# Five tiles of each sample by 32-row matmuls in four row groups, in five turns

## The chip, the cores and the metric

The kernel runs on one core of one Trainium2 chip. Times are microseconds (us) of that core for one execution of the whole program. Engines: PE is TensorE (PEld its weight loads), DVE VectorE, ACT ScalarE, POOL GpSimd, SP SyncE.

## The reference

The input x has 16 samples of 16 channels of 512 x 512 float32. Each sample is normalised over groups of two channels, convolved with a 3 x 3 kernel of its own, and added to x:

```
def conv(x):
    pooled = x.mean(axis=(2, 3))
    routing = softmax(pooled @ fc_w.T + fc_b, axis=1)      # three experts
    kernels = einsum('bn,noihw->boihw', routing, w_experts)
    xp = pad(x, 1 row and column on each side, mode='reflect')
    return one convolution 16 -> 16 channels per sample(xp, kernels) + bias
out = x + conv(group_norm(x, groups=8, eps=1e-5))
```

## The kernel before, in words

**Tiles.** A tile holds eight rows of all 16 channels of a sample: 128 partitions (channel, row) by 512 columns. It gives six output rows, and the first and last row of the image besides, so that a sample is 85 tiles, in 17 groups of five (`GROUP`). All 16 samples are 1360 tiles. A matrix of 128 x 128 for each of the three column shifts (`KW`) holds the sample's kernel, its scale and the added x. Float32 data are split in a high and a low float32r part, so one column shift is three matmuls: w_hi with x_hi, w_lo with x_hi, w_hi with x_lo (L324). A tile is nine matmuls of 512 columns into one PSUM bank, `acc[:, i, :]`, i being the tile's place in its group; their weights are loaded anew for each matmul.

**Per tile.** ACT makes `x_hi` from the ring of loaded tiles (`high`, L359), DVE `x_lo` (`low`, L436), POOL copies the two reflected end columns of both (`ends`, L273), and PE may start (semaphore `ends_ready`, two for each tile). When PE is done (`conv_done`), ACT writes the bank with the bias into `results` (`result`, L368; semaphore `y_ready`), and SP stores it (L207). `x_hi`, `x_lo`, `acc` and `results` have five places. On ACT the `result` of a tile in place i comes ahead of the `high` of the next group's tile in place i; that `high` overwrites what the tile's matmuls read.

**Loads.** The ring `tiles` holds 18 groups, a sample and one group. SP issues a tile's load (L189) when the low part of the tile that it replaces is made (`lo_ready`), and behind it, in one order, the store of the previous group's tile in that place. DVE also takes the statistics of the following sample (`tile_stats`, L443) between the low parts.

**Sample boundary.** DVE's order for the last group of a sample and the first of the next is written out in `boundary` (L541): the statistics are joined (L458 to L478), PE sums them over partitions in small matmuls (L304, L305, L309, L313), the experts are mixed and split in three weight parts (`weight_parts`, L508, the last of which waits until all of the old sample's matmuls are done), and then come `first_low(2)`, two statistics, `first_low(3)`, one statistic, `first_low(4)`. POOL stores the image's first row (L261) after the ends of group 1's tile in place 0; before ACT makes group 2's first tile, it waits for that store.

**PE.** `conv` (L315) waits for this tile's ends, for the bank to be emptied (`y_ready`), in a sample's first tile also for one weight part per column shift (L323), and then issues nine matmuls. `sample` (L332) runs group 0, a loop over groups 1 to 15, and group 16 with the next sample's small matmuls between. All the kernel's convolution matmuls have line L325.

Of the kernel before, what the change touches and what calls it, by code (L numbers as in the profile page):

```python
# [25 lines left out]
GROUP = 5  # L26
# [3 lines left out]
KW = 3  # L30


def conv_kernel(nc, x, expert_rows, bias, fc_wT, fc_b, constants, selections, out):
    B, C, H, W = x.shape
    E = fc_wT.shape[1]
    TILES = (H - 2) // STEP
# [7 lines left out]
    with ExitStack() as ctx:  # L44
        def sb(name, shape, dt=F32):
            return ctx.enter_context(nc.sbuf_tensor(name, shape, dt))

        def sem(name):
            return ctx.enter_context(nc.semaphore(name))
# [4 lines left out]
        x_hi = sb("x_hi", [P, GROUP, W + 2], F32R)  # L54
        x_lo = sb("x_lo", [P, GROUP, W + 2], F32R)
# [3 lines left out]
        w_hi = sb("w_hi", [P, KW, P], F32R)  # L59
        w_lo = sb("w_lo", [P, KW, P], F32R)  # L60
# [45 lines left out]
        acc = ctx.enter_context(nc.psum_tensor("acc", [P, GROUP, W], F32))  # L106
# [15 lines left out]
        def band_columns(j):  # L122
            return acc[:, j // PER_BANK, (j % PER_BANK) * COLS:(j % PER_BANK + 1) * COLS]
# [28 lines left out]
        weights_ready = sem("weights_ready")  # L152
# [3 lines left out]
        lo_ready = sem("lo_ready")  # L156
        ends_ready = sem("ends_ready")
        conv_done = sem("conv_done")
        y_ready = sem("y_ready")

        held_before = [0]
# [41 lines left out]
        @block.sync  # L203
        def _(sp):
            def store(g, dst, i):
                sp.wait_ge(y_ready, g * GROUP + i + 1)  # L206
                sp.dma_start(dram_rows(out, dst + i * STEP + 1, STEP), results[0:INNER, i]).then_inc(y_stored[i], 16)  # L207

            first_loads(sp, range(0, GROUP, 2))

            for i in range(GROUP):
                sp.wait_ge(x_loaded[i], 16 * GROUPS)
                load(sp, GROUPS * GROUP * W, C * H, i)

            def turn(g, stores=True):

                at, src = ring_start(sp, g), first_row(sp, g + RING_GROUPS, "load_at")
                if stores:
                    dst = first_row(sp, g - 1, "store_at")
                loaded = held(sp, "loaded_count", (g + RING_GROUPS) * 16, 16 * ALL_GROUPS)  # L220
                for i in range(GROUP):
                    sp.wait_ge(lo_ready, g * GROUP + i + 1)  # L222
                    sp.wait_ge(x_loaded[i], loaded)  # L223
                    load(sp, at, src, i)
                    if stores:
                        store(g - 1, dst, i)

            turn(0, stores=False)
            with sp.Fori(1, ALL_GROUPS - RING_GROUPS) as g:  # L229
                turn(g)  # L230
            with sp.Fori(ALL_GROUPS - RING_GROUPS - 1, ALL_GROUPS) as g:
                dst = first_row(sp, g, "store_at")
                for i in range(GROUP):
                    store(g, dst, i)
            for i in range(GROUP):
                sp.wait_ge(y_stored[i], 16 * ALL_GROUPS)
            sp.wait_ge(top_stored, 16 * B)
            sp.wait_ge(bottom_stored, 16 * B)
# [60 lines left out]
        @block.tensor  # L299
        def _(pe):  # L300
            def sum_means(s):

                pe.wait_ge(mean_summed, s + 1)
                pe.matmul(mean_sums[:, 0:1], group_w, mean_sum[:], start=True, stop=True)  # L304
                pe.matmul(mean_sums[:, 1:2], out_group_w, mean_sum[:], start=True, stop=True).then_inc(means_ready, 1)  # L305

            def sum_variance(s):
                pe.wait_ge(var_summed, s + 1)
                pe.matmul(variance, group_w, var_sum[:], start=True, stop=True).then_inc(variance_ready, 1)  # L309

            def sum_logits(s):
                pe.wait_ge(fc_in_ready, s + 1)
                pe.matmul(logit_sum, ones[:, :], fc_in[:, :], start=True, stop=True).then_inc(logits_summed, 1)  # L313

            def conv(s, j, i, fresh_banks=False, fresh_weights=False, last_of_sample=False):  # L315

                n = (s * GROUPS + j) * GROUP + i
                pe.wait_ge(ends_ready, 2 * (n + 1))
                if not fresh_banks:
                    pe.wait_ge(y_ready, n - GROUP + 1)  # L320
                for k in range(KW):
                    if fresh_weights:
                        pe.wait_ge(weights_ready, s * KW + k + 1)  # L323
                    for w, part in ((w_hi, x_hi), (w_lo, x_hi), (w_hi, x_lo)):  # L324
                        mm = pe.matmul(acc[:, i, :], w[:, k, :], part[:, i, k:k + W],  # L325
                                       start=k == 0 and w is w_hi and part is x_hi,
                                       stop=k == KW - 1 and part is x_lo)
                    if last_of_sample and k < KW - 1:
                        mm.then_inc(shift_done, 1)
                mm.then_inc(conv_done, 1)  # L330

            def sample(s, first=False, last=False):  # L332
                for i in range(GROUP):
                    conv(s, 0, i, fresh_banks=first, fresh_weights=i == 0)
                with pe.Fori(1, GROUPS - 1) as j:
                    for i in range(GROUP):
                        conv(s, j, i)
                for i in range(GROUP):
                    if not last and i < 3:
                        (sum_means, sum_variance, sum_logits)[i](s + 1)  # L340
                    conv(s, GROUPS - 1, i, last_of_sample=i == GROUP - 1)

            pe.wait_ge(taps_loaded, 16 * 3)
            for j in range(ROWS):
                pe.matmul(band_columns(j), select[:, j], taps, start=True, stop=True)  # L345
            pe.matmul(bias_sum, select[0:C, ROWS], bias_sb, start=True, stop=True).then_inc(bands_ready, 1)
            pe.wait_ge(setup_done, 1)
            sum_means(0)
            sum_variance(0)
            sum_logits(0)  # L350
            sample(0, first=True)
            with pe.Fori(1, B - 1) as s:
                sample(s)
            sample(B - 1, last=True)

        @block.scalar
# [337 lines left out]
```

## Time and profile before

| | |
|---|---|
| two runs | 2995.07 and 2996.09 us, median 2995.58 |
| span of the profiled execution | 2996.4 us |
| PE busy | 2882.7 us, 96% |
| DVE, ACT, POOL busy | 1994.3 (67%), 1774.9 (59%), 456.2 us (15%) |
| convolution matmuls (L325) | 3 x 4080, 394 to 397 ns each |
| results (L368), high (L359), low (L436) | 1360 each, 690, 714 and 742 ns |
| loads, stores | 1326 + 34 of 256 KB, 1360 of 192 KB |

The profile is of one execution, whose own time is this span to within a microsecond of the runs. Matmuls are pipelined: one takes some 0.4 us from start to end, but the next starts after some 0.23 us, so PE's busy time counts the overlap once. Times in the rows below are in us from the start of the span; in a row of the timeline the first number is the start and the second the duration, and brackets hold the idle time of the engine before it and who ended it.

### The profile page before, as it was taken

What the parts mean: (1) busy time and instruction counts of PE and PEld (TensorE: products, weight loads), DVE (VectorE), ACT (ScalarE), POOL (GpSimd) and SP (SyncE); (2) the same over time, 40 slices, a digit from 0 to 9 for tenths busy, and PEclk for the clock granted to TensorE, in tenths of its full rate; (3) what the DMA queues carried; (4) which work ended last, traced back from release to release, by engine and by line L of the source; (5) the groups of instructions that cost most, each with busy time, mean ns of one, the idle gap of its engine ahead of it and who ended that gap; (6) DMA issues with size and microseconds to landing.
All of it is one profiled execution on the core that took longest, in us unless ns stands there. A gap on an engine that the chain in (4) does not pass through costs nothing.

```text
span 2996.4 us, 63268 instructions
## 1 busy us (share of the span) xinstructions
PE 2882.7 (96%) x12386; PEld 2327.7 (78%) x12386; DVE 1994.3 (67%) x3260; ACT 1774.9 (59%) x2769; POOL 456.2 (15%) x2779
## 2 busy tenths in 40 slices
PE   0699999999999999999999999999999999999999
PEld 0588887878788787887878788787887878788887
DVE  6767667676766767667676676767667676676533
ACT  0466666666666666666666666666666656666665
POOL 0111111111111111111111111111111111111111
PEclk9999999999999999999999999999999999999999
DMA  9676777777777677777777777777777777777433
GB/s 256 192 221 211 220 220 211 220 211 219 218 211 220 210 220 212 219 220 211 220 212 219 220 212 220 211 219 212 220 219 214 216 214 217 219 214 220 145 95 93
DMA packets 349452, 625.71 MB, mean 209 GB/s; under 512 B 44176, under 2 KB 44192, under 8 KB 349440
## 3 DMA queue, kind: packets, MB, share of 16 engines
q1 hardware_dynamic: 343264, 615.16, 69.0%
q10 hardware_dynamic: 4896, 8.92, 1.1%
q0 software_dynamic: 1280, 1.50, 0.2%
q14 instruction: 8, 0.07, 0.0%
q8 instruction: 4, 0.07, 0.0%
HBM read 356.97 MB, written 268.44 MB: 209 GB/s over the span
## 4 chain that ended last, share of the span: by engine, by line
PE 79%; SPq 12%; issue 4%; DMA 3%; DVE 2%; ACT 0%; DVEq 0%; POOL 0%; POOLq 0%; ACTq 0%
PE acc L325 78%; SPq L207 5%; SPq L189 5%; DMA tiles<-x_dram 3%; DVE x_lo L436 1%; SPq L167 1%; DVE stats L443 1%; SPq L229 0%; SPq L206 0%; ACT x_hi L359 0%; SPq L222 0%; PE small L304 0%; PE small L305 0%; SPq L223 0%; ACT results L368 0%
## 5 line engine op out<-in xcount | busy, mean ns | idle before, releaser
L325 PE MATMUL acc<-x_hi,w_hi 128*128 128x512 f32 x4080 | 1616.2, 396 | 4.2 <-DVE w_lo L516 4.2
L325 PE MATMUL acc<-x_lo,w_hi 128*128 128x512 f32 x4080 | 1618.2, 397 | 0.0
L325 PE MATMUL acc<-x_hi,w_lo 128*128 128x512 f32 x4080 | 1609.1, 394 | 0.0
L368 ACT ACTIVATE results<-acc,numbers 128x512 f32<-128x512 f32 x1360 | 938.3, 690 | 1123.7 <-PE acc L325 1104.0
L443 DVE BATCH_NORM_STATS2 stats<-tiles (+2 forms) x1360 | 934.8, 692 | 685.8 <-DMA tiles<-x_dram 676.8
L436 DVE SCALAR_TENSOR_TENSOR x_lo<-tiles,numbers,x_hi 128x512 fp32r<-128x512 f32 x1360 | 1008.6, 742 | 262.9 <-ACT x_hi L359 160.9
L359 ACT ACTIVATE x_hi<-tiles,numbers 128x512 fp32r (+1 forms) x1360 | 970.3, 714 | 9.7 <-DVE numbers L470 9.7
L325 PEld LDWEIGHTS acc<-x_hi,w_lo 128*128 128x128 f32 x4080 | 770.8, 189 | 184.6
L325 PEld LDWEIGHTS acc<-x_hi,w_hi 128*128 128x128 f32 x4080 | 770.6, 189 | 182.9 <-issue 4.3
L325 PEld LDWEIGHTS acc<-x_lo,w_hi 128*128 128x128 f32 x4080 | 768.2, 188 | 181.7
L273 POOL CAST x_lo<-x_lo 128x2 fp32r<-128x2 f32 x1360 | 261.1, 192 | 2421.8 <-DVE x_lo L436 2421.8
L273 POOL CAST x_hi<-x_hi 128x2 fp32r<-128x2 f32 x1360 | 258.2, 190 | 0.0
L304 PE MATMUL small<-numbers,consts 128*128 128x1 f32 x32 | 6.3, 266 | 93.1 <-DVE numbers L462 93.1
L304 PEld LDWEIGHTS small<-numbers,consts 128*128 128x128 f32 x32 | 5.0, 195 | 99.7 <-issue 79.4
L359 ACT ACT_TABLE_LOAD x1 | 1.3, 1283 | 83.7 <-DMA tiles<-x_dram 83.7
L450 DVE BATCH_NORM_AGGREGATE numbers<-stats 128x2 f32<-128x480 f32 x16 | 37.0, 2314 | 0.0
L255 POOL TENSOR_TENSOR numbers<-numbers 128x1 f32<-128x1 f32 x16 | 9.0, 562 | 81.0 <-DVE numbers L482 81.0
L505 DVE SCALAR_TENSOR_TENSOR small<-bands,numbers,small 128x384 f32<-128x384 f32 x32 | 19.9, 623 | 1.1
L261 POOL DMA_DIRECT2D out_dram<-results x32 | 16.4, 512 | 23.1 <-ACT results L368 17.9
L515 DVE CAST w_hi<-small 128x128 fp32r<-128x128 f32 x48 | 14.0, 291 | 4.9 <-PE acc L325 1.1
L516 DVE TENSOR_TENSOR w_lo<-small,w_hi 128x128 fp32r<-128x128 f32 x48 | 14.0, 291 | 1.6
L345 PE MATMUL acc<-results 48*128 48x144 f32 x16 | 4.2, 454 | 9.1 <-DMA results<-bias_dram 9.1
(53 smaller groups left out, 127.5 us busy)
## 6 DMA issues: line engine op xcount, KB each, us to landing
tiles<-x_dram SPq DMA_DIRECT2D x1326, 256.0 KB, 4.0
out_dram<-results SPq DMA_DIRECT2D x1360, 192.0 KB, 3.5
tiles<-x_dram ACTq DMA_DIRECT2D x34, 256.0 KB, 5.0
out_dram<-results POOLq DMA_DIRECT2D x32, 32.0 KB, 3.3
results<-selections_dram POOLq DMA_DIRECT2D x1, 216.0 KB, 5.6
consts<-constants_dram POOLq DMA_DIRECT2D x1, 195.0 KB, 4.4
results<-expert_rows_dram POOLq DMA_DIRECT2D x1, 27.0 KB, 6.2
results<-bias_dram POOLq DMA_DIRECT2D x1, 0.1 KB, 6.4
```

The costliest lines, as they stand in the source:

```text
L167: eng.reg_mov(register, value)
L189: eng.dma_start(slot(at, i), dram_rows(x, src + i * STEP, ROWS)).then_inc(x_loaded[i], 16)
L207: sp.dma_start(dram_rows(out, dst + i * STEP + 1, STEP), results[0:INNER, i]).then_inc(y_stored[i], 16)
L261: pool.dma_start(dram_rows(out, dst + row, 1), results[partition:partition + C, t % GROUP]).then_inc(stored, 16)
L273: nc.gpsimd.tensor_copy(part[:, 0:W + 2:W + 1], part[:, 2:W:W - 3]).then_inc(ends_ready, 1)
L325: mm = pe.matmul(acc[:, i, :], w[:, k, :], part[:, i, k:k + W], start=k == 0 and w is w_hi and part is x_hi, stop=k == KW - 1 and part is ...
L359: act.activation(x_hi[:, i, 1:W + 1], slot(at, i), ACT.Identity, bias=neg_mean[:, bass.ds(s, 1)]).then_inc(hi_ready, 1)
L368: act.activation(results[:, i], acc[:, i, :], ACT.Identity, bias=out_bias[:, 0:1]).then_inc(y_ready, 1)
L436: dve.scalar_tensor_tensor(x_lo[:, i, 1:W + 1], slot(at, i), neg_mean[:, bass.ds(s, 1)], x_hi[:, i, 1:W + 1].bitcast(F32), ALU.add, ALU.su ...
L443: dve.bn_stats(stats[:, bass.ds(j * GROUP + i, 1), :].rearrange("p o k -> p (o k)"), slot(at, i)).then_inc(stats_done, 1)
L450: dve.bn_aggr(mean_var[:, 0, :], stats[:, 0:EARLY, :]).then_inc(aggregated, 1)
L505: link(dve.scalar_tensor_tensor(w_full[:], bands[:, e], mix[:, e:e + 1], w_full[:], ALU.mult, ALU.add), base)
```

## The change

A sample's first five tiles (group 0) are no longer five calls of `conv` but one `conv_by_quarters`. It waits once for the ends of all five tiles, for the last result of the old sample and for all three weight parts. Each matmul of 128 rows (partitions) is replaced by four of 32 rows, on partitions 0 to 31, 32 to 63, 64 to 95 and 96 to 127 (q = 0 to 3), which are the four row groups of the array. The four parts of a tile add up in its bank at different times: in turn t, row group q works on the tile in place (t - q) mod 5, so that in a turn the four row groups write four different banks. A turn is nine such quadruples (36 matmuls); five turns make 180 matmuls in place of 45. Between turns PE waits until the last matmul of each of the four row groups is done (`quarters_done`). All five tiles are announced to ACT together, by the last matmul. The other 80 tiles of a sample are computed as before.

```diff
+        quarters_done = sem("quarters_done")
...
+            def conv_by_quarters(s, fresh_banks=False):
+
+                n = s * TILES
+                pe.wait_ge(ends_ready, 2 * (n + GROUP))
+                if not fresh_banks:
+                    pe.wait_ge(y_ready, n)
+                pe.wait_ge(weights_ready, (s + 1) * KW)
+                touched = [0] * GROUP
+                for turn in range(GROUP):
+                    if turn:
+                        pe.wait_ge(quarters_done, s * (4 * (GROUP - 1)) + 4 * turn)
+                    for k in range(KW):
+                        for w, part in ((w_hi, x_hi), (w_lo, x_hi), (w_hi, x_lo)):
+                            last = k == KW - 1 and part is x_lo
+                            for q in range(4):
+                                i = (turn - q) % GROUP
+                                at = slice(q * 32, q * 32 + 32)
+                                mm = pe.matmul(acc[:, i, :], w[at, k, :], part[at, i, k:k + W],
+                                               start=touched[i] == 0, stop=touched[i] == 35)
+                                touched[i] += 1
+                                if last and turn < GROUP - 1:
+                                    mm.then_inc(quarters_done, 1)
+                mm.then_inc(conv_done, GROUP)
+
             def sample(s, first=False, last=False):
-                for i in range(GROUP):
-                    conv(s, 0, i, fresh_banks=first, fresh_weights=i == 0)
+                conv_by_quarters(s, fresh_banks=first)
```

## Rows read from the trace of the kernel before

**Rows 1.** The page, part 1: busy us, share of the span, instructions, by engine.

```profile
PE 2882.7 (96%) x12386; PEld 2327.7 (78%) x12386; DVE 1994.3 (67%) x3260; ACT 1774.9 (59%) x2769; POOL 456.2 (15%) x2779
```

**Rows 2.** Waits: who waited <- for whom: us in total, times, longest us.

```profile
PE small L304 <- DVE numbers L462: 93.1, 15, 79.3
...
PE acc L325 <- DVE w_lo L516: 4.2, 1, 4.2
...
ACT results L368 <- PE acc L325: 1104.0, 1339, 7.5
```

**Rows 3.** Chain of waits in order of time: start us, us, what, pieces.

```profile
277.63 170.22 PE acc L325 x729
```

**Rows 4.** Timeline: start us, us, engine, line, operation; PE's first matmul of sample 1.

```profile
283.89 0.40 PE L325 MATMUL acc<-x_hi,w_hi 128*128 128x512 f32 x1
```

**Rows 5.** Timeline, start of sample 1, DVE and POOL.

```profile
284.42 0.29 DVE L516 TENSOR_TENSOR w_lo<-small,w_hi 128x128 fp32r<-128x128 f32 x1
...
285.30 1.28 DVE L443 BATCH_NORM_STATS2 stats<-tiles 128x6 f32 x2
...
288.76 0.19 POOL L273 CAST x_hi<-x_hi 128x2 fp32r<-128x2 f32 x1
```

**Rows 6.** Timeline, end of sample 0, DVE, weight loads (PEld) and PE.

```profile
272.18 0.16 DVE L462 TENSOR_REDUCE numbers<-numbers 128x1 f32<-128x3 f32 x1
...
272.39 0.30 PEld L304 LDWEIGHTS small<-numbers,consts 128*128 128x128 f32 x2 [0.44 <-DVE numbers L462]
...
272.60 0.30 PEld L305 LDWEIGHTS small<-numbers,consts 128*128 128x128 f32 x2
...
272.86 0.48 PE L325 MATMUL acc<-x_hi,w_hi 128*128 128x512 f32 x1
...
273.17 0.39 PE L325 MATMUL acc<-x_hi,w_lo 128*128 128x512 f32 x1
```

**Rows 7.** Timeline, start of sample 14.

```profile
2632.78 0.40 PE L325 MATMUL acc<-x_hi,w_hi 128*128 128x512 f32 x1
...
2637.66 0.19 POOL L273 CAST x_hi<-x_hi 128x2 fp32r<-128x2 f32 x1
```

**Rows 8.** Timeline, start of sample 15, all engines.

```profile
2812.88 0.40 PE L325 MATMUL acc<-x_hi,w_hi 128*128 128x512 f32 x1
...
2815.84 0.71 ACT L359 ACTIVATE x_hi<-tiles,numbers 128x512 fp32r x1
...
2816.04 0.18 POOL L273 CAST x_hi<-x_hi 128x2 fp32r<-128x2 f32 x1
...
2816.69 0.76 DVE L436 SCALAR_TENSOR_TENSOR x_lo<-tiles,numbers,x_hi 128x512 fp32r<-128x512 f32 x1 [1.00 <-ACT x_hi L359]
...
2817.72 0.18 POOL L273 CAST x_hi<-x_hi 128x2 fp32r<-128x2 f32 x1
```

**Rows 9.** Timeline, PE at the start of sample 0.

```profile
101.89 0.76 PE L325 MATMUL acc<-x_hi,w_hi 128*128 128x512 f32 x1 [4.20 <-DVE w_lo L516]
...
107.02 0.39 PE L325 MATMUL acc<-x_hi,w_hi 128*128 128x512 f32 x1
```

**Rows 10.** Timeline, POOL at the start of sample 0.

```profile
105.91 0.18 POOL L273 CAST x_hi<-x_hi 128x2 fp32r<-128x2 f32 x1
```

**Rows 11.** Timeline, PE and ACT, end and start of a sample.

```profile
281.53 0.40 PE L325 MATMUL acc<-x_lo,w_hi 128*128 128x512 f32 x1
...
282.03 0.69 ACT L368 ACTIVATE results<-acc,numbers 128x512 f32<-128x512 f32 x1 [0.79 <-PE acc L325]
...
282.61 0.71 ACT L359 ACTIVATE x_hi<-tiles,numbers 128x512 fp32r x1
...
293.78 0.69 ACT L368 ACTIVATE results<-acc,numbers 128x512 f32<-128x512 f32 x1 [2.11 <-DMA out_dram<-results]
```

**Rows 12.** Source view of L346: operation, count: ns min/median/max, first and last start, forms.

```profile
L346 PEld LDWEIGHTS small<-results x2: 281/304/328, 13.2 to 13.4; 16*128 16x128 f32 x2
```

**Rows 13.** Timeline, L325's first weight load.

```profile
101.86 0.29 PEld L325 LDWEIGHTS acc<-x_hi,w_hi 128*128 128x128 f32 x1 [4.26 <-issue]
```

## The prediction, made before the changed kernel was built or run

> **What bounds the kernel now.** I read the busy times first, then the waits, then the timeline at the sample boundaries. PE is busy 96% of the span [rows 1]. In the waits PE waits for a data engine only while the kernel starts up: 93.1 us in all before L304, of which 79.3 is one wait, and 4.2 us once before L325; no wait of L325 is listed after that, while ACT waited 1104 us for PE [rows 2]. The chain of waits has runs of 729 matmuls (81 tiles of nine) in 170.22 us without a gap [rows 3]: **0.2335 us from one matmul to the next**, 2.10 us a tile. So PE sets the time, and a pause of PE is paid in full, because its 12,240 convolution matmuls follow each other at a pace that nothing else sets. 2% of this kernel is 60 us, about what a measurement can tell from no change.
>
> **What the change leaves alone.** It touches 80 of 1360 tiles (five in each of 16 samples). 45 matmuls of 128 rows become 45 "packs" of four 32-row matmuls. Each row group still has to stream 45 times 512 columns, so no arithmetic is saved: even with the four parts quite side by side a pack costs what a matmul costs now. The queues get no new instruction; only the moments move at which ends, loads and stores are released.
>
> **Part 1: the wait for all five tiles.** PE now starts tile 0 of a sample when tile 0 is ready; after the change it waits for the ends of tile 4. At the start of sample 1 the first matmul ran at 283.89 [rows 4]. DVE meanwhile makes the third weight part, then tiles 2, 3 and 4 with three statistics between them, and POOL's last cast for tile 4 ends at 288.76 + 0.19 = 288.95 [rows 5]. Neither is held up by PE after the old sample's last tile, so they don't move: the pause is 5.06 us, plus 0.05 us to wake PE (L462 ends at 272.18 + 0.16, L304 starts at 272.39 [rows 6]). I compared 14 such boundaries; all give 5.06 or 5.07, and the last is 2632.78 against 2637.66 + 0.19 [rows 7]. That is 14 x 5.11 = 71.5 us. The fifteenth has no statistics between: 2812.88 against 2816.04 + 0.18 [rows 8], 3.4 us. In sample 0 PE began at 101.89 [rows 9] and the last cast ends at 105.91 + 0.18 [rows 10]: 4.2 us. Together **79 us**, nearly certain. The waits for all three weight parts and for the last result of the old sample cost nothing, because they end before the casts: the third w_lo is done at 284.42 + 0.29 [rows 5], and tile 4's x_hi is queued on ACT behind that result. If a faster DVE took that cover away, these waits would end the pause.
>
> **Part 2: the end of the first group.** All five tiles are now announced together. Tile 0 of group 1 cannot be made before ACT has emptied the first bank, because ACT's next x_hi is queued behind that result. The chain after the last part: 0.40 for that matmul, 0.10 until ACT starts (281.53 + 0.40, 282.03), 0.58 to the next x_hi (282.61) [rows 11], 0.71 for it, 0.14 until DVE, 0.76 for x_lo, 0.45 until both casts are through [rows 8], 0.05 to PE: 3.19 us. Less the 0.23 at which the next matmul would have come, plus 0.08 for a restart (after a wait the first matmul takes 0.48, and the next follows 0.31 later, not 0.23 [rows 6]): 3.04 us, **16 x 3.04 = 49 us**. Its ends are 2.8 and 3.3 us each (45 and 53). Tiles 1 to 4 of group 1 then come at least every 1.4 us (ACT 0.58 + 0.71 [rows 8, 11], DVE 0.76 and half of 1.28 for a statistic [rows 5, 8]), against the 2.1 us that PE takes, so no second pause follows. SP's queue holds group 1's loads and group 0's stores behind these tiles, and POOL's top-row store comes behind tile 0's casts; ACT, which waits for stores before it makes group 2's first tile, idles 2.11 us there now (until 293.78 [rows 11]). It would be later by about as much as the chain, some 3 us; group 1's five tiles are 10.5 us of work for PE, and tile 0 of group 2 takes 3.2 of them after tile 0 of group 1, so I cost it at nothing. Without that cover those 3 us would stand in PE's way.
>
> **Part 3: the four waits between turns.** Each waits for the last four matmuls of a turn: 0.40 to the end, 0.05 to 0.10 to wake, 0.08 for the restart, 0.53 to 0.58. Behind the waiting instruction stand the parts of the next turn only; nobody but PE waits for a turn. Without it the next pack would have started 0.08 to 0.30 us after the last part, so a wait costs 0.23 to 0.50 us. I take 0.40: 64 x 0.40 = **26 us** (15 to 32).
>
> **Part 4: the packs.** No row shows 32-row matmuls in different row groups, so this is bounded. Below: 0.2335 us for a pack, since the streams keep their 512 columns. Above, if the four weight loads go one behind the other: L304 and L305 load twice each, at 272.39 and 272.60 [rows 6], 0.105 us a load, 0.11 with rounding; and a load of 16 rows, early in the kernel, takes 304 ns where L325's first takes 290 [rows 12, 13], so fewer rows don't make a load shorter. Four are 0.42 to 0.44. I take **0.30**, nearer to the lower end, because four parts use together the same partitions, columns and bytes as one matmul of L325, which is the nearest row, while L304's loads replace weights in the same rows; a third of the way up is for three more loads and matmuls to be issued. 720 packs x (0.30 - 0.2335) = **48 us** (0 to 70).
> The Trainium skill (TensorE: Matmul & The Clock Gate, "Measured speedup vs the span model") gives four 32-row tiles of 512 columns as 3.07 times as fast as one after the other. By it a pack would be 4 x 0.2335 / 3.07 = 0.304 us, an estimate, and the sum would stay within 3 us; no run here shows it yet.
>
> **Part 5: the clock.** The first twelve matmuls of the kernel, after the long idle start, took from 101.89 to 107.02 [rows 9]: 0.43 us each, as 512 columns take at 1.2 GHz, then 0.2335, near 2.4 GHz. That is 5.13 against 2.80 us, a loss of 2.3 us. Does a pause of 5 us bring it back? No row has a pause between 0.5 and 79 us: the cost is 0 to 2.3 us for each of 15 boundaries (sample 0 pays already), 0 to 35. I take half, **17 us**.
> The same page ("HAM oscillation") tells of a kernel whose PE lost its full clock in each DMA wait of a few microseconds; by that the term would be the upper end, 35 us, and the time 18 us longer.
>
> **Sum.** 79 + 49 + 26 + 48 + 17 = 219 us on the profiled span of 2996.4: **3215 us**. The median of the runs is 2995.6, less than 1 us away, so no correction. With each term at its end this case spans 3135 (79 + 45 + 15) to 3265 (79 + 53 + 32 + 70 + 35).
>
> **Rivals.**
> *A, the weight loads queue.* A pack takes 0.43 us, four loads of 0.108. For it: L304's spacing and the load of few rows. Against: those loads share rows. 720 x 0.197 = 142 instead of 48, turns 32: 79 + 49 + 32 + 142 + 17 = 319, **3315 us** (3290 to 3351). Side by side at the low clock throughout the first groups (0.43 a pack) gives the same time.
> [...]
> *B, the row groups don't work side by side at all*, or the change's slices don't become row groups: 4 x 0.2335 = 0.934 a pack, 720 x 0.70 = 504 us, total 79 + 49 + 15 + 504 + 17 = 664, **3660 us**. Half way there, queueing loads at the low clock, is some 3550. Against it: the parts share neither rows nor banks in a turn.
> *C, not slower.* PE's pace would not be its own but that of its supply, and a pause would be won back. The floor of a matmul is 512 columns at 2.4 GHz = 0.213 us, so at most 0.020 x 720 = 14.4 us a sample could be recovered against some 13.7 lost: **about 2995 us**. It decides from 0.014 us a matmul (219 - 60 = 159 us over 11,520 matmuls). Against: L325 waits for nothing, and ACT waits for PE before 1339 of its 1360 results [rows 2].
>
> **Chances.** Forecast 0.52, A 0.32, B 0.13, C 0.03. The range goes from the forecast's lower end to A's upper end, 3135 to 3355, and leaves out B, C and a little of the edges. Only C is not slower by over 2%: slower 0.97, within 0.02, faster 0.01.
>
> **What would show it.** PE idle 5.1 us before each first group, released by POOL's casts on x_hi; 3 us idle before group 1's first matmul, released the same way; four releases of PE by PE in each first group; 45 packs in 10.5 to 15 us by the window of a first group (19 to 20 us for A, 42 for B), with weight loads of different row groups that start together (or 0.108 apart for A); after a pause, matmuls 0.43 apart for some 5 us or not. The other 1280 tiles keep 2.10 us each; if they become faster, C has its point.

## The result and the profile after

The changed kernel takes **3214.8 us** (3214.37 and 3215.22) against 2995.58: ratio 1.072, 95% interval 1.0697 to 1.0744. Forecast were 3215 us. That the figures meet is luck in part: two terms of the sum were wrong in opposite directions, the packs (48 us forecast, none measured) and the clock (17 forecast, 56 measured). The text below takes them apart.

The page of the changed kernel (part 1), and its span and mean granted clock:

```profile
PE 2963.3 (92%) x14546; PEld 2365.8 (74%) x14546; DVE 1991.6 (62%) x3260; ACT 1766.9 (55%) x2769; POOL 450.8 (14%) x2779
```
```profile
core 0: 3213.5 us, clock 0.977
```

PE's busy share fell from 96% [rows 1] to 92%, and the mean granted clock is 0.977, where it was 1.000 before. PE's waits (in us: total, times, longest) name three places; L350 are the 32-row matmuls, L326 is the old L325, L305 the old L304:

```profile
PE small L305 <- DVE numbers L486: 96.3, 16, 80.2
PE acc L350 <- POOL x_hi L274: 82.0, 16, 8.5
PE acc L326 <- POOL x_hi L274: 46.2, 16, 2.9
...
PE acc L350 <- PE acc L350: 2.9, 19, 0.2
```

There are 16 pauses of L350 and 16 of L326, both ended by POOL's casts, as forecast; the old kernel had a single wait of L325, 4.2 us in sample 0 [rows 2]. The wait of L305, 93.1 us before, is 96.3. PE waited for its own parts in this list only 19 times, 2.9 us in all, though each of the 16 samples has four turns to wait for; what the turns cost must be read from the starts. The timeline of PE over the start of sample 1 (start, duration, x4 is one pack of four parts):

```profile
296.55 0.39 PE L326 MATMUL acc<-x_lo,w_hi 128*128 128x512 f32 x1
301.97 0.80 PE L350 MATMUL acc<-x_hi,w_hi 32*128 32x512 f32 x4 [5.03 <-POOL x_hi L274]
302.56 0.64 PE L350 MATMUL acc<-x_hi,w_lo 32*128 32x512 f32 x4
...
305.12 0.46 PE L350 MATMUL acc<-x_hi,w_lo 32*128 32x512 f32 x4
305.41 0.41 PE L350 MATMUL acc<-x_lo,w_hi 32*128 32x512 f32 x4
305.96 0.51 PE L350 MATMUL acc<-x_hi,w_hi 32*128 32x512 f32 x4
306.29 0.41 PE L350 MATMUL acc<-x_hi,w_lo 32*128 32x512 f32 x4
306.52 0.41 PE L350 MATMUL acc<-x_lo,w_hi 32*128 32x512 f32 x4
```

The four parts of a pack begin within some 0.02 us of each other. The first pack comes 5.42 us after the old sample's last matmul, 5.18 more than one pace. Its successors come 0.43 us apart (302.56 to 305.12 is six paces), then 0.23 (306.29 to 306.52). Between 305.41 and 305.96 lies a wait between turns. **A pack at the full clock costs 0.23 us, what one matmul of 128 rows costs [rows 3]**. The weight loads (PEld) of the first two packs of that turn:

```profile
305.96 0.19 PEld L350 LDWEIGHTS acc<-x_hi,w_hi 32*128 32x128 f32 x4 [0.58 <-PE acc L350]
...
306.07 0.19 PEld L350 LDWEIGHTS acc<-x_hi,w_lo 32*128 32x128 f32 x4
```

Four loads are through in 0.19 us; one load of 128 rows at the full clock takes 0.19 us as well (189 ns on average in the kernel before). They don't queue. The end of the first group and the start of group 1, all engines:

```profile
315.47 0.40 PE L350 MATMUL acc<-x_lo,w_hi 32*128 32x512 f32 x4
315.93 0.69 ACT L392 ACTIVATE results<-acc,numbers 128x512 f32<-128x512 f32 x1 [17.50 <-PE acc L350]
316.52 0.71 ACT L383 ACTIVATE x_hi<-tiles,numbers 128x512 fp32r x1
...
317.42 0.75 DVE L460 SCALAR_TENSOR_TENSOR x_lo<-tiles,numbers,x_hi 128x512 fp32r<-128x512 f32 x1 [15.43 <-ACT x_hi L383]
...
318.45 0.18 POOL L274 CAST x_hi<-x_hi 128x2 fp32r<-128x2 f32 x1
...
318.76 0.69 PE L326 MATMUL acc<-x_hi,w_hi 128*128 128x512 f32 x1 [2.89 <-POOL x_hi L274]
...
319.25 0.63 PE L326 MATMUL acc<-x_hi,w_lo 128*128 128x512 f32 x1
...
319.68 0.63 PE L326 MATMUL acc<-x_lo,w_hi 128*128 128x512 f32 x1
...
322.52 0.40 PE L326 MATMUL acc<-x_hi,w_hi 128*128 128x512 f32 x1
```

This is the chain of [rows 8, 11] for the second time: last part 315.47, ACT 315.93, x_hi 316.52, x_lo 317.42, casts until 318.63, PE 318.76, with 3.29 us between the starts. What the forecast did not have is behind it: the matmuls of group 1 are again 0.43 us apart until 322.52. The windows (stretch, us; busy us and count of PE, PEld, DVE, ACT and POOL; then the granted clock, DMA share and GB/s) show both stretches:

```profile
301.97:305.96 3.99, 3.85 (x36) 2.79 (x37) 0.02 (x1) 0.00 (x0) 0.53 (x1) 0.59 0.78 225
305.96:315.90 9.94, 9.50 (x144) 6.92 (x144) 0.00 (x0) 0.00 (x0) 0.00 (x0) 1.00 0.03 8
318.76:322.50 3.74, 3.73 (x9) 2.97 (x10) 3.74 (x8) 3.23 (x6) 1.42 (x7) 0.54 0.58 162
```

In the first and third the granted clock is 0.59 and 0.54 and in the second 1.00: PE worked at 1.2 GHz for most of the former and at 2.4 GHz in the latter, as the spacings of 0.43 and 0.23 us say. In the second window DMA rests (0.03), since no low part is made and no load released.

Start to start, over all 16 samples and against the kernel before, the 217.1 us of span come out like this:

| | forecast | measured |
|---|---|---|
| pause ahead of the first group: 14 x 5.18, 3.4, and 5.3 in sample 0 (107.17 against 101.89 [rows 9]) | 79 | 81 |
| pause behind it, 16 x 3.05 | 49 | 49 |
| turns: 64 x (0.32 and 0.10 for the slower restart) | 26 | 27 |
| packs at the full clock beyond 0.2335 us | 48 | 0 |
| low clock in the first group | 17 | 30 |
| low clock in group 1, 16 x 1.64 | 0 | 26 |
| rest of the sample, the mean sum's wait in it | 0 | 4 |

### The profile page after: what moved, and what is told of

Read it like the earlier page. It is cut to its first block, busy times and chain, and to the rows that moved or that the text cites. A ratio compares the mean times of both kernels' runs of the same rounds, so it can differ in the third digit from the quotient of the medians.

```text
span 3213.5 us, 67500 instructions
## 1 busy us (share of the span) xinstructions
PE 2963.3 (92%) x14546; PEld 2365.8 (74%) x14546; DVE 1991.6 (62%) x3260; ACT 1766.9 (55%) x2769; POOL 450.8 (14%) x2779
## 4 chain that ended last, share of the span: by engine, by line
PE 81%; SPq 7%; issue 4%; DMA 3%; DVE 3%; ACT 1%; DVEq 1%; POOL 0%; ACTq 0%; POOLq 0%
PE acc L326 73%; PE acc L350 7%; SPq L190 3%; SPq L208 3%; DMA tiles<-x_dram 3%; DVE x_lo L460 2%; DVE stats L467 1%; ACT x_hi L383 1%; DMA out_dram<-results 0%; SPq L168 0%; SPq L230 0%; PE small L305 0%; POOL x_lo L274 0%; ACT results L392 0%; POOL x_hi L274 0%
## 5 line engine op out<-in xcount | busy, mean ns | idle before, releaser
L326 PE MATMUL acc<-x_hi,w_hi 128*128 128x512 f32 x3840 | 1532.7, 399 | 46.2 <-POOL x_hi L274 46.2
L326 PE MATMUL acc<-x_lo,w_hi 128*128 128x512 f32 x3840 | 1533.1, 399 | 0.0
L326 PE MATMUL acc<-x_hi,w_lo 128*128 128x512 f32 x3840 | 1523.7, 397 | 0.0
L326 PEld LDWEIGHTS acc<-x_hi,w_hi 128*128 128x128 f32 x3840 | 731.2, 190 | 222.4 <-ACT results L392 53.0
L326 PEld LDWEIGHTS acc<-x_hi,w_lo 128*128 128x128 f32 x3840 | 731.4, 190 | 175.1
L326 PEld LDWEIGHTS acc<-x_lo,w_hi 128*128 128x128 f32 x3840 | 728.6, 190 | 173.2
L350 PE MATMUL acc<-x_hi,w_hi 32*128 32x512 f32 x960 | 119.8, 484 | 91.2 <-POOL x_hi L274 82.0
L350 PEld LDWEIGHTS acc<-x_hi,w_hi 32*128 32x128 f32 x960 | 54.1, 212 | 136.2 <-issue 76.3
L350 PE MATMUL acc<-x_hi,w_lo 32*128 32x512 f32 x960 | 108.9, 437 | 0.0
L350 PE MATMUL acc<-x_lo,w_hi 32*128 32x512 f32 x960 | 108.5, 433 | 0.0
L305 PE MATMUL small<-numbers,consts 128*128 128x1 f32 x32 | 6.3, 266 | 96.3 <-DVE numbers L486 96.3
L305 PEld LDWEIGHTS small<-numbers,consts 128*128 128x128 f32 x32 | 5.0, 195 | 102.9 <-issue 80.2
L350 PEld LDWEIGHTS acc<-x_lo,w_hi 32*128 32x128 f32 x960 | 55.2, 214 | 10.5
L350 PEld LDWEIGHTS acc<-x_hi,w_lo 32*128 32x128 f32 x960 | 55.9, 217 | 7.3
```

What stands on the lines that cost most here:

```text
L350: mm = pe.matmul(acc[:, i, :], w[at, k, :], part[at, i, k:k + W], start=touched[i] == 0, stop=touched[i] == 35)
```

## The experiments

Each ratio is to the kernel before, on the same chip in the same stretch of time. Beside the first four kernels of the table the kernel before had a median of 2998.0, beside the next four 2998.6 and beside the last four 2994.8 us, where it had 2995.6 beside the changed kernel. So a difference between medians of different stretches carries some 4 us that are not the kernels'.

| kernel | median us | ratio, 95% interval |
|---|---|---|
| full_start | 3102.6 | 1.0347 (1.0329 to 1.0364) |
| full_joint | 3078.6 | 1.0279 (1.0256 to 1.0302) |
| full_both | 3191.7 | 1.0645 (1.0628 to 1.0663) |
| full_both_turns | 3213.9 | 1.0723 (1.0705 to 1.0740) |
| fill_first | 3189.8 | 1.0638 (1.0616 to 1.0660) |
| fill_both | 3198.5 | 1.0664 (1.0641 to 1.0686) |
| early_tile0 | 3197.3 | 1.0672 (1.0633 to 1.0712) |
| one_group_at_a_time | 3873.6 | 1.2919 (1.2890 to 1.2949) |
| fill_both_split | 3143.3 | 1.0495 (1.0479 to 1.0511) |
| early_split | 3136.1 | 1.0471 (1.0455 to 1.0487) |
| after_split | 3188.9 | 1.0644 (1.0627 to 1.0660) |
| before_split | 2982.8 | 0.9957 (0.9943 to 0.9970) |

### Everything but the 32-row matmuls

Four kernels put the change's waits on the kernel before, one by one, with 128-row matmuls. The start wait alone (full_start):

```diff
+                n = s * TILES
+                pe.wait_ge(ends_ready, 2 * (n + GROUP))
+                if not first:
+                    pe.wait_ge(y_ready, n)
+                pe.wait_ge(weights_ready, (s + 1) * KW)
                 for i in range(GROUP):
-                    conv(s, 0, i, fresh_banks=first, fresh_weights=i == 0)
+                    conv(s, 0, i, fresh_banks=first)
```

> The kernel before, with one part of the change: 128-row matmuls throughout, but PE waits once for the ends of all five tiles, the last result and all three weight parts; each tile is still announced alone. Theory 1 (the pause costs its 5.1 us and then a stretch at the low clock, whatever rows the matmuls have): the changed kernel's trace gives 81 us for the 16 pauses and about 1.9 us at the low clock after each of 15, 29 us: 2996 + 110 = 3106 us. Theory 2 (the low clock of the changed kernel's first groups comes from the 32-row matmuls): the pauses alone, 3077 us.

Measured 3102.6, 105 us above the kernel before: nearer to the 110 of theory 1 than to the 81. In its trace the parts are larger than expected, and one of them is a gain. The pauses are 84 us, 5.40 in 14 samples; the slow matmuls behind them 40 us, 2.7 a sample; and the mean sum (L304), at which the kernel before waits 13.8 us besides its start [rows 2], waits no more:

```profile
PE small L304 <- DVE numbers L468: 79.5, 1, 79.5
```

So 14 us of this pause were won back; who had been late at the mean sum comes at the end of the experiments. The joint announcement alone (full_joint, `conv` announces `done` tiles):

```diff
...
-                    conv(s, 0, i, fresh_banks=first, fresh_weights=i == 0)
+                    conv(s, 0, i, fresh_banks=first, fresh_weights=i == 0, done=GROUP if i == GROUP - 1 else 0)
```

> The kernel before, with the other wait of the change alone: 128-row matmuls, each tile starts when it is ready, but the first five tiles of a sample are announced to ACT together by the last matmul. Theory 1 (the chain result, x_hi, x_lo, ends makes a pause of 3.05 us ahead of group 1, and that pause too brings a stretch at the low clock of 1.6 us): 16 x 4.65 = 74 us, 3070 us. Theory 2 (the low clock after this pause needs the first pause or the 32-row matmuls ahead of it): 16 x 3.05 = 49, 3045 us.

Measured 3078.6, 81 us above its kernel before, nearer to the 74 than to the 49. Behind 13 of its 16 pauses the matmuls are slow, behind three not. Both edits together (full_both):

> Both waits of the change with 128-row matmuls, no turns. Theory 1 (packs are free, a wait between turns costs 0.42 us of PE): the changed kernel less 64 x 0.42 = 27 us, 3215 - 27 = 3188 us, with low clock after both pauses of each sample. Theory 2 (32-row matmuls bring the low clock): 3188 less 29 + 26 = 3133 us.

Measured 3191.7, which is theory 1's time. The timeline of PE at its start of sample 1, and behind the second pause of that sample:

```profile
303.42 0.63 PE L325 MATMUL acc<-x_lo,w_hi 128*128 128x512 f32 x1
303.85 0.63 PE L325 MATMUL acc<-x_hi,w_hi 128*128 128x512 f32 x1
...
306.17 0.39 PE L325 MATMUL acc<-x_hi,w_lo 128*128 128x512 f32 x1
...
317.69 0.39 PE L325 MATMUL acc<-x_hi,w_lo 128*128 128x512 f32 x1
317.93 0.39 PE L325 MATMUL acc<-x_lo,w_hi 128*128 128x512 f32 x1
```

Full-height matmuls come 0.43 us apart (303.42, 303.85) after this pause too; from 305.46 on they are at 0.23. So the low clock belongs to the pause, not to the 32 rows. It does not follow each pause, though. Theory 1 had it behind both, and here the second pause, 3.03 us, is followed by matmuls at 0.23 (317.69, 317.93) in ten of 16 samples and by slow ones in six. What these samples save is lost again at the mean sum, whose waits are 32 us besides the start, against 16 in the changed kernel; so the total tells nothing of this. In the changed kernel all 16 second pauses bring a low stretch; what decides it was not tested. And with four waits between the tiles (full_both_turns):

```diff
...
+                    if i:
+                        pe.wait_ge(tile_over, s * (GROUP - 1) + i)
...
```

> As the kernel with both waits and 128-row matmuls, and PE also waits for its own last matmul between the five tiles of the first group, four waits a sample like those between the turns. It has everything of the change but the 32-row matmuls. Theory 1 (a pack of four costs what one matmul costs): the time of the changed kernel, 3215 us within 3. Theory 2 (a pack costs 0.30 us, as forecast, and the trace hides it): 48 us less, 3167 us.

Measured **3213.9**, against 3214.8 of the changed kernel, whose ratio (1.0720) is inside this one's interval. What the change costs is in its waits; replacing 720 matmuls by 2880 parts costs nothing that these runs can tell. They can't tell more than some 5 us, the half width of the interval, and this kernel's waits are not quite the same: its first pause is 0.2 us longer, and between its tiles lie 0.63 us from start to start where the turns have 0.56. That a pack costs no more than a matmul rests on the spacing of 0.23 us as well. The four waits add 22 us here, 0.35 us each, with what they change elsewhere.

### The packs' side-by-side work, taken away

one_group_at_a_time issues the same 36 parts of a turn row group by row group:

```diff
-                    for k in range(KW):
-                        for w, part in ((w_hi, x_hi), (w_lo, x_hi), (w_hi, x_lo)):
-                            last = k == KW - 1 and part is x_lo
-                            for q in range(4):
+                    for q in range(4):
+                        for k in range(KW):
+                            for w, part in ((w_hi, x_hi), (w_lo, x_hi), (w_hi, x_lo)):
+                                last = k == KW - 1 and part is x_lo
```

> The changed kernel with the parts of a turn in another order: the nine parts of row group 0, then the nine of row group 1, and so on; the same 180 matmuls with the same banks and waits. Theory 1 (parts run side by side only because neighbours in the order belong to different row groups): parts cost 0.2335 us each instead of a quarter of it, a turn some 8.2 us instead of 2.1, 80 x 26 x 0.2335 = 486 us more, 3700 us. Theory 2 (PE looks far enough ahead to overlap them anyway): 3215 us.

Measured 3873.6: 659 us more than the changed kernel, where 486 were expected, so theory 1 holds in kind and misses in size. Where row group 0 hands over to row group 1 in its first turn (timeline, PE), and the window over its whole first group:

```profile
342.66 0.62 PE L350 MATMUL acc<-x_lo,w_hi 32*128 32x512 f32 x1
342.67 1.04 PE L350 MATMUL acc<-x_hi,w_hi 32*128 32x512 f32 x2
343.26 0.88 PE L350 MATMUL acc<-x_hi,w_lo 32*128 32x512 f32 x2
343.69 0.88 PE L350 MATMUL acc<-x_lo,w_hi 32*128 32x512 f32 x2
```
```profile
340.37:395.60 55.23, 55.00 (x180) 0.50 0.06 18
```

The x2 rows hold a part of each row group: row group 1's first runs from 342.67, ahead of row group 0's seventh, which starts at 343.09. Three parts of each row group run beside the last three of the one before, so a turn of 36 parts is shorter than 36 paces. But the parts of one row group are 0.43 us apart and not 0.23: the granted clock is 0.50 over all 55 us of the first group, though PE never idles there for more than a turn's wait; why it stays there was not tested. First groups take 16 x 55.2 = 883 us here and 224 us in the changed kernel, 659 more, which is the whole difference. Expected were more parts one behind the other, at the full clock.

### The low clock and where it goes

fill_first puts work in the first pause: as soon as tile 0 is ready, 21 matmuls on it, whose result the first pack overwrites.

```diff
+FILL_1 = 21
...
+                pe.wait_ge(ends_ready, 2 * (n + 1))
+                if not fresh_banks:
+                    pe.wait_ge(y_ready, n - GROUP + 1)
+                pe.wait_ge(weights_ready, s * KW + 1)
+                for _ in range(FILL_1):
+                    pe.matmul(acc[:, 0, :], w_hi[:, 0, :], x_hi[:, 0, 0:W], start=True, stop=True)
                 pe.wait_ge(ends_ready, 2 * (n + GROUP))
```

> The changed kernel, with 21 extra 128-row matmuls on tile 0's data ahead of the wait for all five tiles (their result is overwritten), 4.9 us of work in the pause of 5.1 us. The pause stays as long. Theory 1 (PE's idleness in the pause brings the low clock): the first group runs at the full clock, 15 x 1.9 = 29 us less, 3186 us; the second pause and its low clock stay. Theory 2 (32-row matmuls bring it, or the wait itself): 3215 us.

Measured 3189.8, **25 us less for 336 matmuls more**. Its PE at the same place:

```profile
293.01 5.07 PE L342 MATMUL acc<-x_hi,w_hi 128*128 128x512 f32 x21
298.20 0.51 PE L357 MATMUL acc<-x_hi,w_hi 32*128 32x512 f32 x4
298.54 0.40 PE L357 MATMUL acc<-x_hi,w_lo 32*128 32x512 f32 x4
298.77 0.41 PE L357 MATMUL acc<-x_lo,w_hi 32*128 32x512 f32 x4
```

The pause is filled until 298.08, and the packs run 0.23 apart from the second on. So the low stretch behind the first pause comes of PE's idleness. fill_both fills the second pause as well, behind the group's announcement:

```diff
+FILL_2 = 15
...
                 mm.then_inc(conv_done, GROUP)
+                for _ in range(FILL_2):
+                    pe.matmul(small[:, 2, 0:KW * P], w_hi[:, 0, :], w_hi[:].rearrange("p k m -> p (k m)"),
+                              start=True, stop=True)
```

> As the kernel with the first pause filled, and 15 extra matmuls of 384 columns on the weights into an unused bank behind the first group, some 2.6 us of the second pause of 3.05. Theory 1: the low clock of both is gone, 29 + 26 = 55 us less than the changed kernel, 3160 us, the two pauses and the turns being what is left (81 + 49 + 27 us more than before). Theory 2: no difference, 3215 us.

Measured 3198.5: **not 30 us less than fill_first but 9 more** (some 4 of them by a later start of the first group). Neither theory had that. No matmul of group 1 is slow any more, but its waits (all engines) and PE at the mean sum of a sample show where the time went:

```profile
ACT results L403 <- DMA out_dram<-results: 880.2, 1086, 1.4
...
PE small L307 <- DVE numbers L497: 118.4, 16, 78.9
```
...and PE's timeline there:
```profile
1445.42 0.38 PE L307 MATMUL small<-numbers,consts 128*128 128x1 f32 x2 [2.76 <-DVE numbers L497]
...
1447.24 0.63 PE L328 MATMUL acc<-x_lo,w_hi 128*128 128x512 f32 x1
1447.67 0.63 PE L328 MATMUL acc<-x_hi,w_hi 128*128 128x512 f32 x1
```

The mean sum (L307 here) now waits for 118.4 us in all, less its start 2.6 us a sample where the changed kernel waits 1.1, and in ten samples this new pause brings a low stretch of its own (1447.24 to 1447.67, 0.43). ACT waits for stores 1086 times, which it did 20 times in the kernel before and 87 times in the changed one. Someone else had come to be late.

The same in the other experiment that shortens the second pause. early_tile0 announces tile 0, complete after turn 3, one turn before the others (the last turn waits for this announcement in place of the fourth quarter):

```diff
...
-                                if last and turn < GROUP - 1:
+                                if last and turn == GROUP - 2 and i == 0:
+                                    mm.then_inc(conv_done, 1)
+                                elif last and turn < GROUP - 1:
                                     mm.then_inc(quarters_done, 1)
-                mm.then_inc(conv_done, GROUP)
+                mm.then_inc(conv_done, GROUP - 1)
```

> The changed kernel, but tile 0, which is complete after the fourth of five turns, is announced to ACT then, and the other four after the fifth. Theory 1 (the second pause is the chain from the announcement of tile 0 to its successor's ends, 3.05 us, and the last turn of 2.4 us then covers most of it): a pause of 0.65 us and no low clock behind it, 16 x (2.4 + 1.6) = 64 us less, 3151 us. Theory 2 (the pause is set by the whole group, its stores or loads): no change, 3215 us.

Measured 3197.3, 17 less where 64 were expected. Its waits of PE:

```profile
PE small L305 <- DVE numbers L490: 119.8, 16, 77.5
...
PE acc L326 <- POOL x_hi L274: 6.4, 17, 0.4
```

The pause did shrink, from 46.2 to 6.4 us: the chain was read rightly. Less the start of the kernel, 26 us of it came back as waits at the mean sum, and some 20 more as slow matmuls behind those waits.

### Who is late: SP's queue

In the changed kernel's timeline of SP, from the moment that group 1's first low part releases it:

```profile
318.38 0.60 SPq L190 DMA_DIRECT2D tiles<-x_dram  x1
319.27 0.62 SPq L208 DMA_DIRECT2D out_dram<-results  x1
...
326.73 0.62 SPq L208 DMA_DIRECT2D out_dram<-results  x1
328.83 0.60 SPq L190 DMA_DIRECT2D tiles<-x_dram  x1
```

Ten issues in a row, 0.84 to 0.99 us from one to the next and 2.10 from the last of a group to the first of the next, with no wait between: 10.45 us from group to group, where PE's 45 matmuls take 10.51. In the waits of SP for low parts, the kernel before (first line) and the changed one (second) have 18 and 33 in 1326 loads:

```profile
SPq L189 <- DVE x_lo L436: 53.8, 18, 6.9
```
```profile
SPq L190 <- DVE x_lo L460: 256.9, 33, 14.7
```

The ten issues leave it no slack. While group 0 runs it rests (DMA share 0.03 above), and afterwards it gains 0.06 us a group at most: it cannot catch up before the sample's end, where the mean sum needs the last statistics of the next sample. From group 1's first matmul to that sum lie 158.9 + 1.4 = 160.3 us in the changed kernel and 157.4 + 3.0 = 160.4 in fill_both, start to start: PE's low clock is in the first figure and not in the second, and the sum comes at the same time. It also fits full_start, whose only pause lies where SP has not yet come to rest: the queue catches up in it and issues the load that group 1's first low part releases 6.5 us ahead of group 1's first matmul, where it is 2.0 us ahead in the kernel before and 0.4 in the changed one (sample 1), and PE does not wait at the mean sum.

Four kernels test it. The stores of the tiles in places 1 and 3 are issued by ACT behind its next x_hi, so that SP has eight issues in a group, with the same bytes:

```diff
-                    if stores:
+                    if stores and i % 2 == 0:
                         store(g - 1, dst, i)
...
+            def store_odd(g, dst, i):
+                if i % 2:
+                    act.wait_ge(y_ready, g * GROUP + i + 1)
+                    act.dma_start(dram_rows(out, dst + i * STEP + 1, STEP), results[0:INNER, i]
+                                  ).then_inc(y_stored[i], 16)
```

> The kernel with both pauses filled, and the stores of the tiles in places 1 and 3 issued by ACT behind its x_hi of the next group, no longer by SP; the same bytes. SP's queue then has 8 issues in a group where it had 10. Theory 1 (SP's queue, 10.45 us a group without a wait, is what the stretch from group 1 to the mean sum waits for, so the low clock that was taken away came back as a longer wait at the mean sum): that wait falls from 3.0 us to 1 or less and the low clock behind it goes, 15 x 3 = 45 us less, 3150 us. Theory 2 (the bytes on the DMA engines are the limit): unchanged, 3198 us.

> The kernel that announces tile 0 a turn earlier, with the stores of places 1 and 3 issued by ACT, not SP. Theory 1 (SP's queue holds up the mean sum): the 46 us expected of the early announcement and not seen come out, about 3150 us. Theory 2 (the DMA engines' bytes, or the DVE chain itself): unchanged, 3197 us.

> The changed kernel with the stores of places 1 and 3 issued by ACT, not SP. Here the wait at the mean sum is 1.4 us a sample. Theory 1 (with SP relieved only the last part of that wait goes, as PE with its low clock in group 1 is nearly as late as SP): 0.5 to 1 us a sample less, 3200 to 3208 us. Theory 2 (ACT's issues delay its results and x_hi, which stand in the chain of the second pause): some 2 x 0.6 us a sample more, 3225 to 3235 us.

> The kernel before with the stores of places 1 and 3 issued by ACT, not SP. PE waits 0.9 us a sample at the mean sum there, 14 us in all. Theory 1 (that wait is SP's backlog too): 8 to 14 us less, 2982 to 2988 us, faster than both kernels. Theory 2 (it is the chain from PE over ACT and DVE to the mean sum): 2996 us or a few more.

Measured 3143.3, 3136.1, 3188.9 and 2982.8. Each taken against the kernel before of its own stretch, that is 51, 57, 25 and 12 us less than without the edit. All four go the way of theory 1, and fill_both_split and before_split in size too. early_split gained some 14 us more than expected, as the 16 us that the changed kernel too waits at the mean sum went with the rest. after_split lies 11 us below its range: it loses the whole 1.1 us a sample at the mean sum (1.4 in the expectation, counted from the start of the matmul before), and in seven samples also the low stretch in group 1. In fill_both_split the wait of the mean sum is the one at the kernel's start and no other:

```profile
PE small L307 <- DVE numbers L511: 77.5, 1, 77.5
```

And in before_split, PE's waits and SP's for low parts:

```profile
PE small L304 <- DVE numbers L476: 76.4, 1, 76.4
```
```profile
SPq L189 <- DVE x_lo L450: 533.1, 711, 5.8
```

SP now waits for its tile 711 times instead of 18: it has become the one that is early. before_split, 0.4% faster than the kernel before (ratio 0.9943 to 0.9970), is **the fastest kernel of this study**. The bytes on the DMA engines were not the limit. Whether it is the issuing itself or something else in SP's queue that takes the 0.9 us an issue, and what a cheaper step from group to group (2.10 us) would give, was not tried.

With SP relieved and both pauses filled, the granted clock is 1.000 and the sum closes within 4 us without any clock term: fill_both_split is 160.5 us above before_split, and the pauses and turns are 81 + 49 + 27 = 157.

## Why the prediction was right, and where it was not

**What bounds the kernel.** "PE sets the time, and a pause of PE is paid in full" held for the second pause and, but for the 14 us that full_start won back, for the first. But PE's pace is not the only one: SP's queue takes 10.45 us a group against PE's 10.51. I read PE's waits and not SP's. The prediction says that PE waits for a data engine only while the kernel starts up; that is a misreading of [rows 2], where 79.3 of the 93.1 us are the start and the other 13.8 are waits at 14 sample boundaries, 0.9 us a sample. It was this queue's backlog: before_split has none of it.

**Part 1, right.** 81 us against 79; the pause is 5.18 us in 14 samples, 3.38 in the last. Of the two microseconds one is sample 0, where the last cast ended 1 us later than in the kernel before, and one the 0.07 us by which each of the 14 pauses was longer.

**Part 2, right in its size, wrong in its surroundings.** The chain gives 3.05 us, forecast were 3.04. Wrong is the step "so I cost it at nothing" for SP's queue, which was checked against group 2's first tile only, and not to the end of the sample. It cost little here (the mean sum's wait rose by 2 us in all), because PE lost as much at the low clock in the meantime; it is why a shorter second pause gives so little back.

**Part 3, right.** 27 us by the trace, 22 by the runs with full-height matmuls, against 26 forecast.

**Part 4, wrong: 48 us forecast, 0 measured.** The step that failed is the third of the way from 0.2335 up to 0.43 "for three more loads and matmuls to be issued". The argument ahead of it, that the nearest row is L325 and not L304, was right and should have been followed to its end. The Trainium skill's 3.07 times (TensorE: Matmul & The Clock Gate, "Measured speedup vs the span model") would give 0.304 us a pack, an estimate. The trace has 0.23, a quarter of four matmuls at this kernel's pace, and the trace decides. Rival A falls with the four loads in 0.19 us, rival B with the packs; one_group_at_a_time, with neighbouring parts in one row group, shows what a turn without most of the overlap costs, 659 us, at the low clock.

**Part 5, wrong: 17 us forecast, 30 + 26 measured in the trace.** The question was the right one, but I asked it of the first pause only; the second has no term in the sum, and no reason is given for that. The answer is near the upper end, 2 us in each first group; and the second pause, 3 us, brings 1.6 us more in this kernel. "No row has a pause between 0.5 and 79 us" was wrong too: the 14 waits at the mean sum are about 1 us each [rows 2], and the kernel before keeps a granted clock of 1.000 over them. The Trainium skill (TensorE: Matmul & The Clock Gate, "HAM oscillation") tells of a kernel whose clock falls in every wait of a few microseconds. The changed kernel's trace agrees, with 1.6 us lost behind each of its 16 pauses of 3.05; full_both's does not, where that happens behind 6 of 16 pauses of the same length, and the measurement decides. I gave the first half of this a sentence and half its price.

So 65 us were forecast for parts 4 and 5 and 56 came, for other reasons. The second low stretch is at the same time no cost that could be saved alone: fill_both took it away and gained nothing.

**Rival C** said that a pause could be won back by a faster PE. No faster pace was seen: groups 1 to 15 take 157.4 us at best, which is 674 paces of 0.2335, PE's own. But full_start won back 14 of some 123 us, by the wait at the mean sum that the kernel before has and it has not. What the rival missed, and I with it, is a second queue with a pace of its own: it catches up in a pause of PE in which it can work, and is too slow to win back one in which it rests.

## What to carry to other kernels

Parts of 32 rows in four row groups, issued in turn, cost here what one full matmul costs: no less where all 128 rows were used, and the waits that keep their banks apart are then pure loss. A pause of PE is priced together with the slow matmuls that may follow it: they followed all pauses of 5.2 us in the changed kernel, and pauses of some 3 us in all 16 samples or in 6, depending on the kernel. Before a pause is called the only price, read the waits of the queue engines too: SP's queue, which goes through a sample's groups without a wait, has a pace within 1% of PE's and takes back what PE is given.

## What the runs showed of the hardware

- Four 32-row weight loads of different row groups took 0.19 us together, as one did, and four matmuls of 512 columns 0.2335 us a pack.
- Matmuls of another row group can start ahead of earlier ones: in one_group_at_a_time the first of row group 1 began at 342.67, while three of row group 0 that were issued before it began at 343.09, 343.52 and 343.94.
- One row group working at a time left the granted clock at 0.50 for all of 55 us, with PE busy 55.0 of 55.2 us; packs of four that began at the same level were at the full clock for the rest of their group.
- Pauses of PE of 3.0 to 3.1 us were followed by a low granted clock in all 16 samples of the changed kernel, in 13 of full_joint and in 6 of full_both; waits of 2.2 to 2.9 us at the mean sum of fill_both in 10 of 15.
- SP issued loads of 256 KB and stores of 192 KB 0.84 to 0.99 us apart in the changed kernel, each issue instruction taking some 0.6 us.
- Extra matmuls made the kernel faster: 336 more in a pause saved 25 us.
